# A fused attention and feed-forward kernel: score products in runs, maxima of two banks at once, one bank for three results

### What does this kernel compute?

```python
def xattn(q, k, v, gamma):            # q (8, 256, 512); 8 heads of 32 channels, 512 positions
    qk = einsum('bhdq,bhdl->bhql', qh, kh) / sqrt(32)
    return gamma * einsum('bhql,bhdl->bhdq', softmax(qk, axis=-1), vh)
def ffn(a, w, scale, scale1):         # rounds a*scale and w*scale1 to float8
    return einsum('bmk,kn->bmn', fp8(a * scale) / scale, fp8(w * scale1) / scale1)
x = x + tanh(g_xattn) * xattn(layernorm(x), ctx, ctx, gamma)
x = x + tanh(g_ffn) * ffn(layernorm(x), w, scale, scale1)
```

### Which lines change?

TensorE takes, twice a step, two transposed scores, four scores, two transposed scores, and then the other products: two chunks of o at once in each half of the even step, all sums in the first half of the odd step, and y in its second half. `ps_s` is one tensor of four banks, two groups of two, and one instruction of VectorE reduces a group. o, sums and y pass through one bank, `ps_acc`, and wait for each other's copies. The orders of ScalarE and VectorE follow; context tiles are loaded and split earlier, in a ring of five, and the loop begins two steps earlier.

```diff
...
 STEPS = TILES * HEADS_PER_TILE // PAIR
 CHUNKS = L // P
 UNITS = PAIR * CHUNKS
+
+BOTH = 2
+MAXIMA = UNITS // BOTH
 SLOTS = 2 * HEADS_PER_TILE
 
 BODY = SLOTS // PAIR
...
 
 
 
-FIRST_STEP, LAST_STEP = -6, STEPS + 10
+FIRST_STEP, LAST_STEP = -8, STEPS + 10
 LAST = TILES - 1
-C_RING = 4
+C_RING = 5
 
 FIRST_ROUNDED_BY_DVE = TILES - 3
 
...
         ones = sb("ones", [P, D])
 
         ps_st = [pb(f"ps_st{n}") for n in range(2)]
-        ps_s = [pb(f"ps_s{n}") for n in range(2)]
-        ps_o = pb("ps_o")
-        ps_den = pb("ps_den")
+        ps_s = es.enter_context(nc.psum_tensor("ps_s", [P, 2, BOTH, L], F32))
+
+        ps_acc = pb("ps_acc")
         ps_small = pb("ps_small")
-        ps_y = pb("ps_y")
 
         def x1_of(t):
 
             return x_res[:, t % 2, :] if in_place(t) else x1[:, t % 2, :]
-
-        def s_bank(s, u):
-
-            return (*ps_s, ps_o, ps_den)[u % 4] if s < 0 else ps_s[u % 2]
 
         def stacks_copied(eng, t):
 
...
                         sp.dma_start(inv_sb[:, t % 2, :], inv_rows[0:P:SUM_STEP, t % 2, :].unsqueeze(1).to_broadcast(
                             [P // SUM_STEP, SUM_STEP, L])).then_inc(inv_broadcast, DMA)
 
-                def load():
+                def load_c():
+
+                    t = (s + 8) // 2
+                    if even and runs(t, TILES):
+                        upto(sp, k_hi_ready, t - C_RING + 1)
+                        upto(sp, k_lo_ready, t - C_RING + 1)
+                        upto(sp, v_t_ready, t - C_RING + 1)
+                        sp.dma_start(c_in[:, t % C_RING, :], c_t[t, :, :]).then_inc(c_loaded[t % C_RING], DMA)
+
+                def load_x():
 
                     t = (s + 6) // 2
                     if even and runs(t, TILES):
                         upto(sp, q_lo_ready, t - 1)
                         sp.dma_start(x_in[:, t % 2, :], x_t[t, :, :]).then_inc(x_loaded[t % 2], DMA)
-                        upto(sp, k_hi_ready, t - C_RING + 1)
-                        upto(sp, k_lo_ready, t - C_RING + 1)
-                        upto(sp, v_t_ready, t - C_RING + 1)
-                        sp.dma_start(c_in[:, t % C_RING, :], c_t[t, :, :]).then_inc(c_loaded[t % C_RING], DMA)
 
                 def load_residual():
                     t = (s - 4) // 2
...
                 gather_sums()
                 stack_head(1)
                 broadcast_sums()
-                load()
+                load_x()
+                load_c()
                 load_residual()
                 store()
 
...
 
             def step(s):
                 even = s % 2 == 0
-                if s == FIRST_STEP + 2:
+                if s == FIRST_STEP + 4:
                     constants()
 
                 t = (s - 6) // 2
...
                 even = s % 2 == 0
 
                 def save_attention():
-                    t = (s - 4) // 2
-                    if even and runs(t, TILES):
+                    t = (s - 3) // 2
+                    if not even and runs(t, TILES):
                         upto(act, pv_done, t + 1)
                         upto(act, x1_ready, t - 1)
-                        nc.scalar.copy(o_sb[:, t % 2, :], ps_o[:]).then_inc(o_saved, 1)
+                        nc.scalar.copy(o_sb[:, t % 2, :], ps_acc[:]).then_inc(o_saved, 1)
 
                 def save_sums():
                     t = (s - 3) // 2
...
                         upto(act, sums_done, t + 1)
 
                         upto(act, den_spread, DMA * t)
-                        nc.scalar.copy(den_sb[:], ps_den[:]).then_inc(den_saved, 1)
+                        nc.scalar.copy(den_sb[:], ps_acc[:]).then_inc(den_saved, 1)
 
                 def save_max_rows():
                     n = s + 1
...
                         nc.scalar.copy(max_rows[:, n % 2, :], ps_small[0:UNITS, 0:P]).then_inc(max_rows_ready, 1)
 
                 def split_k():
-                    t = (s + 5) // 2
-                    if not even and runs(t, TILES):
+                    t = (s + 6) // 2
+                    if even and runs(t, TILES):
                         upto(act, c_loaded[t % C_RING], DMA * (t // C_RING + 1))
                         stacks_copied(act, t - 2)
                         nc.scalar.copy(k_hi[:, t % 2, :], c_in[:, t % C_RING, :]).then_inc(k_hi_ready, 1)
...
                         t = s // 2
                         if u == 0:
 
-                            upto(act, pv_done, t - 1)
+                            upto(act, sums_done, t - 1)
                         nc.scalar.activation(probs[:, t % 2, PAIR * (s % 2) + u // CHUNKS, u % CHUNKS, :],
                                              ps_st[u % 2][:], ACT.Exp, scale=SM_SCALE).then_inc(probs_ready, 1)
 
                 save_attention()
                 exponentials(0)
                 exponentials(1)
-                save_max_rows()
                 normalise_x()
                 normalise_x1()
                 exponentials(2)
                 exponentials(3)
+                save_max_rows()
                 split_q()
-                save_q8()
+                save_sums()
                 exponentials(4)
                 exponentials(5)
                 save_v()
-                save_sums()
+                save_q8()
                 exponentials(6)
                 exponentials(7)
                 split_k()
...
             def step(s):
                 even = s % 2 == 0
 
-                def maximum(u):
+                def maximum(g):
                     n = s + 2
                     if runs(n, STEPS):
-                        upto(dve, s_ready, UNITS * n + u + 1)
-                        if u == 0:
-
+                        upto(dve, s_ready, UNITS * n + BOTH * (g + 1))
+                        if g == 0:
                             upto(dve, max_t_ready, n - 1)
-                        nc.vector.tensor_reduce(neg_max[:, n % 2, u:u + 1], s_bank(s, u)[:], AX, ALU.max,
-                                                negate=True).then_inc(maxed, 1)
+                        nc.vector.tensor_reduce(neg_max[:, n % 2, BOTH * g:BOTH * (g + 1)], ps_s[:, g % 2, :, :], AX,
+                                                ALU.max, negate=True).then_inc(maxed, 1)
 
                 def sum_pair(j):
 
...
                         t = n // 2
                         upto(dve, probs_ready, UNITS * n + CHUNKS * j + 2)
 
-                        upto(dve, pv_done, t - 1)
+                        upto(dve, sums_done, t - 1)
                         h = PAIR * (n % 2) + j
                         nc.vector.tensor_tensor(pair_sums[:, t % 2, h, :], probs[:, t % 2, h, 0, :],
                                                 probs[:, t % 2, h, 1, :], ALU.add).then_inc(pairs_summed, 1)
...
                         upto(dve, y_ready, t + 1)
                         upto(dve, gain_ready, t + 1)
                         upto(dve, y_sb_free[t % 2], DMA * (t // 2 + 1))
-                        nc.vector.scalar_tensor_tensor(out=y_sb[:, t % 2, :], in0=ps_y[:], scalar=ffn_gain[:, t % 2, :],
+                        nc.vector.scalar_tensor_tensor(out=y_sb[:, t % 2, :], in0=ps_acc[:], scalar=ffn_gain[:, t % 2, :],
                                                        in1=x1_of(t), op0=ALU.mult,
                                                        op1=ALU.add).then_inc(y_added, 1)
 
                 if s == -4:
                     low_halves_of_first()
 
-                maximum(0)
-                maximum(1)
-                add_product()
-                if s == STEPS + 3:
-                    finish_last()
-                invert_sums()
-                if not even:
+                if even:
+                    add_product()
+                    maximum(0)
                     sum_pair(0)
-                maximum(2)
-                maximum(3)
-                if even:
+                    round_weights(s, 0)
+                    maximum(1)
+                    measure_x1()
+                    round_weights(s, 1)
+                    maximum(2)
+                    moments_of_x1()
+                    sum_pair(1)
+                    maximum(3)
+                    if s == STEPS + 2:
+                        finish_last()
+                else:
+                    maximum(0)
+                    invert_sums()
                     sum_pair(0)
-                round_weights(s, 0)
-                powers_of_two()
-                maximum(4)
-                maximum(5)
-                measure_x1()
-                round_weights(s, 1)
-                magic_numbers()
-                measure_x()
-                maximum(6)
-                moments_of_x1()
-                moments_of_x()
-                maximum(7)
-                gain_of_rows()
-                sum_pair(1)
-                if s == STEPS + 1:
-                    invert_last()
-                round_to_float8()
+                    round_weights(s, 0)
+                    maximum(1)
+                    powers_of_two()
+                    round_weights(s, 1)
```

(110 more changed lines are left out.)

### What does the profiler show before the change?

The page is one execution under the profiler, slowest core; times in us unless marked ns, Lnnn a source line. Parts: engine busy times, 40 slices in busy tenths (PEclk is TensorE's granted clock), DMA queues, the critical chain, the costliest instruction groups (busy, mean ns, idle before and its releaser), DMA issues.

```text
span 331.8 us, 5714 instructions
## 1 busy us (share of the span) xinstructions
PE 295.1 (89%) x1683; PEld 126.9 (38%) x1696; DVE 292.8 (88%) x506; ACT 221.9 (67%) x426; POOL 186.2 (56%) x262
## 2 busy tenths in 40 slices
PE   0638899999999999999999999999999999998435
PEld 0325434334334444344444444434444344333111
DVE  3657998899998999999999999999999999946884
ACT  4107877868677868786878877786868675874230
POOL 2844092675666574839393929293847552557340
PEclk9999999999999999999999999999999999999855
DMA  3776644365656576574747565757575554142202
GB/s 126 181 235 153 176 94 135 85 179 131 190 133 194 136 212 146 163 188 126 210 118 209 137 213 126 211 129 211 129 217 133 159 133 115 37 105 68 67 32 97
DMA packets 32030, 48.42 MB, mean 146 GB/s; under 512 B 9088, under 2 KB 9344, under 8 KB 32000
## 3 DMA queue, kind: packets, MB, share of 16 engines
q1 hardware_dynamic: 31568, 47.01, 53.9%
q0 software_dynamic: 432, 1.05, 1.1%
HBM read 13.63 MB, written 4.19 MB: 54 GB/s over the span
## 4 chain that ended last, share of the span: by engine, by line
PE 79%; DVE 9%; issue 3%; DMA 3%; SPq 2%; ACT 2%; POOL 1%; POOLq 0%
PE ps_st L836 20%; PE ps_o L861 18%; PE ps_s L849 17%; PE ps_den L867 13%; PE ps_y L946 4%; DVE neg_max L653 4%; PE ps_small L914 3%; SPq L300 2%; DMA stack<-max_rows 2%; PE ps_small L905 2%; PE ps_small L929 2%; DVE pair_sums L665 1%; ACT q_t L560 1%; DMA x_in<-in_x 1%; DVE stats L681 1%
## 5 line engine op out<-in xcount | busy, mean ns | idle before, releaser
L653 DVE TENSOR_REDUCE neg_max<-ps_s 128x1 f32<-128x512 f32 x248 | 162.9, 699 | 17.8 <-PE ps_s L849 16.5
L570 ACT ACTIVATE probs<-ps_st 128x512 f32<-128x512 f32 x256 | 139.2, 593 | 34.0 <-PE ps_st L836 32.1
L849 PE MATMUL ps_s<-stack 96*128 96x512 f32 x248 | 104.6, 425 | 19.0 <-DMA stack<-halves 16.5
L836 PE MATMUL ps_st<-stack 97*128 97x512 f32 x256 | 114.5, 452 | 0.9 <-DMA stack<-max_rows 0.9
L861 PE MATMUL ps_o<-probs,v_t 128*32 128x512 f32 x512 | 68.0, 604 | 0.9 <-ACT o_sb L500 0.8
L836 PEld LDWEIGHTS ps_st<-stack 97*128 97x128 f32 x256 | 48.8, 193 | 50.0 <-issue 26.5
L849 PEld LDWEIGHTS ps_s<-stack 96*128 96x128 f32 x248 | 48.5, 197 | 37.0 <-issue 14.7
L665 DVE TENSOR_TENSOR pair_sums<-probs 128x512 f32<-128x512 f32 x64 | 62.3, 973 | 0.0
L456 POOL TENSOR_TENSOR z<-z,magic 128x512 f32<-128x512 f32 x13 | 16.7, 1281 | 67.4 <-DVE magic L758 67.4
L406 POOL TENSOR_TENSOR rstd<-moments,eps 128x1 f32<-128x1 f32 x32 | 11.8, 368 | 47.3 <-DVE moments L688 35.5
L867 PE MATMUL ps_den<-probs,ones 128*32 128x512 f32 x256 | 33.9, 604 | 0.0
(11 more groups left out here) (83 smaller groups left out, 287.9 us busy)
## 6 DMA issues: line engine op xcount, KB each, us to landing
stack<-halves SPq DMA_DIRECT2D x192, 128.0 KB, 2.8
x_in<-in_x SPq DMA_DIRECT2D x16, 256.0 KB, 2.9
c_in<-in_ctx SPq DMA_DIRECT2D x16, 256.0 KB, 2.9
x_res<-in_x SPq DMA_DIRECT2D x16, 256.0 KB, 3.7
out_x<-y_sb SPq DMA_DIRECT2D x16, 256.0 KB, 3.8
inv_sb<-inv_rows SPq DMA_DIRECT2D x15, 256.0 KB, 3.5
w_f<-in_L_ffn_input POOLq DMA_DIRECT2D x1, 1024.0 KB, 7.0
stack<-max_rows SPq DMA_DIRECT2D x32, 4.0 KB
```

The source lines that it names most:

```text
L570: nc.scalar.activation(probs[:, t % 2, PAIR * (s % 2) + u // CHUNKS, u % CHUNKS, :], ps_st[u % 2][:], ACT.Exp, scale=SM_SCALE).then_inc(pr ...
L653: nc.vector.tensor_reduce(neg_max[:, n % 2, u:u + 1], s_bank(s, u)[:], AX, ALU.max, negate=True).then_inc(maxed, 1)
L836: nc.tensor.matmul(ps_st[u % 2][:], k_stack[0:ONES_ROW + 1, slot, c * P:(c + 1) * P], q_stack[0:ONES_ROW + 1, slot, :], start=True, stop=T ...
L849: nc.tensor.matmul(s_bank(s, u)[:], q_stack[0:ONES_ROW, slot, c * P:(c + 1) * P], k_stack[0:ONES_ROW, slot, :], start=True, stop=True).the ...
```

### What were the times without the change?

| | |
|---|---|
| profiled execution | 333.57 us |
| its span in the profile | 331.8 us |
| TensorE busy | 295.1 us (89%) |
| VectorE busy | 292.8 us (88%) |
| ScalarE busy | 221.9 us (67%) |
| GpSimd busy | 186.2 us (56%) |
| 160 to 200 us: TensorE / VectorE / ScalarE busy | 39.77 / 38.93 / 31.39 us |
| VectorE, maxima (L653) | x248, 162.9 us, mean 699 ns |
| VectorE, pair sums (L665) | x64, 62.3 us, mean 973 ns |
| TensorE, `ps_s` (L849) and `ps_st` (L836) | x248 and x256, mean 425 and 452 ns |
| granted TensorE clock, mean | 0.972 of full speed |

### What was expected?

The prediction took TensorE and VectorE to bound the middle together: both lose 0.7 us of 17 a tile, at most 11 us in all, almost half given back, leaving 6 to 7 us, hence 327 us, range 319 to 337.

### Did it help?

Run time went up by 13.2%.

The changed kernel takes 378.11 us (median of four, 375.57 to 381.08) against 334.03 us for the kernel before beside it: ratio 1.1324, 95% interval 1.1225 to 1.1424. The span of the profiled execution grows from 331.8 to 377.5 us.

What follows compares the result with a forecast made beforehand.

Steps and rivals of the forecast that it cites:

- Both engines bound the middle, so both must become shorter: Middle, 160 to 200 us: TensorE busy 39.77 of 40 us, VectorE 38.93, so a gain needs both shortened.
- TensorE saves about 0.8 us a tile, as seven groups of narrow products become three: TensorE, middle: each group costs 0.19 us for the change of kind; four fewer groups save about 0.8 us a tile.
- VectorE saves 0.7 us a tile in eight double maxima: VectorE, middle: eight fewer instructions a tile, each with an estimated fixed part of 0.09 us, save about 0.7 us.
- Almost half of the 11 us is given back, by the one bank and ScalarE's 0.6 us copy of the sums: Middle: TensorE waits for ScalarE's copies out of the shared bank; exponentials behind the sums come 0.6 us later.
- the 11 us: Whole kernel: the most that both engines' saving of 0.7 us of 17 a tile could bring in all.
- 6 to 7 us over sixteen tiles: Whole kernel: the net gain expected after almost half of at most 11 us is given back.
- The strongest way to the other side, about 339 us: Middle: late max rows delay GpSimd's normalised o; VectorE's statistics wait about 0.4 us a tile, besides the bank's handovers.
- Fill and drain stay about as long: Start and end of the kernel: their length was expected to stay about the same.

### Why was the prediction wrong?

The forecast was 327 us, with 319 to 337 as the range; measured were 378.11.

**The main cause of the outcome** is two waits of ScalarE in each tile of two steps, which hold back exponentials and with them TensorE. One stands at the rounding of k, the copy into `k_hi` (2.76 us in the tile from 152 us on): the change does it one step earlier, while the last transfers that read the old `k_hi` are still queued behind the max rows (the transposed maxima), which the change also copies later. The other stands at the normalisation of x (3.24 us in that tile): the moments, and the rounding numbers that GpSimd works off ahead of them, stand in VectorE's order behind a maximum of scores that TensorE makes only after a run of sums. The second wait lengthens the first, since the max rows are copied behind that normalisation. With both all but removed by small reorderings (max rows transposed and copied early, rounding numbers and moments ahead of that maximum), and everything else of the change kept, the two waits fell from 19.0 and 29.5 us to 2.2 and 1.9 us between 80 and 280 us, a tile from 20.95 to 17.03 us and the kernel from 378.11 to 339.68 us. The early max rows alone gave 353.51 us, the moments and rounding numbers ahead alone 351.84.

**Point by point:**

- *Both engines bound the middle, so both must become shorter.* Right before the change (TensorE 199.2 us busy from 80 to 280 us, VectorE 193.8), but the sum went on as if they stayed full. After it they were busy 170.6 and 148.2 us.
- *TensorE saves about 0.8 us a tile, as seven groups of narrow products become three.* The mechanism holds: sixteen products of o with nothing between them hold TensorE for 1.85 us (150.46 to 152.31), two groups of 0.99 before, and that without the 0.19 us of the changes of kind which two separate groups pay each. With both waits removed TensorE was busy 16.5 us a tile in place of 17.3 (193.75 of 200 us at 17.03 us a tile, 199.19 at 17.40): the 0.8 us are there.
- *VectorE saves 0.7 us a tile in eight double maxima.* Right in kind, a little too much: a double maximum takes a slot of 1.14 us (149.70 to 150.84), two single ones took 1.20. That is 0.06 in place of 0.09 us, or 0.5 us a tile. The Trainium skill (VectorE: DVE Perf Modes, section "The perf-mode tier table") gives `tensor_reduce` only the plain mode; the trace agrees, with 0.54 us more for 512 elements more.
- *Almost half of the 11 us is given back, by the one bank and ScalarE's 0.6 us copy of the sums.* This is the step that failed. In the middle the bank costs TensorE nothing that its waits show: without the two waits of ScalarE, TensorE waited 0.8 us for exponentials and 4.7 us for maxima in 200 us, and never for a copy out of the bank (in the last tiles 1.9 us in three waits). What was given back, and far more, came from a place that the sum had no term for, the new positions in the in-order streams of ScalarE, VectorE and the queue: 39 us over eleven tiles. With both waits removed a tile is 0.37 us shorter than before the change, about the 0.4 us that 6 to 7 us over sixteen tiles come to; that is luck in part, as it is TensorE's waits for maxima (0.4 us a tile) that give back half there, and not the bank.
- *The strongest way to the other side, about 339 us: late max rows delay the inverted sums, GpSimd's normalised o and with it VectorE's statistics, 0.4 us a tile.* The late max rows did cost time, but on another path. The statistics waited 18.4 us in ten waits from 80 to 280 us; with the max rows early and nothing else changed they still waited 20.2 us in eleven, and with the rounding numbers and moments ahead 1.5 us, so their wait came from VectorE's order and not from the late rows. These cost their time through the rounding of k: with them early alone the kernel came down by 24.6 us.
- *Fill and drain stay about as long.* They grew by 2.2 and 4.5 us (the second counted from the twelfth tile on). In the order with both waits removed they grew by 5.5 and 5.1 us, and this is why it stays, at 339.68 us, 1.4% above the kernel before although its tiles are shorter. The cause of this stays open.

**In some tiles the clock added to it.** From 152 to 156 us TensorE was busy 2.13 of 4 us, and its granted clock then fell to 0.50, the lower level of 1.2 GHz, in the middle of the sums. Stretches of the changed kernel (stretch, its length, busy us and instructions of PE, PEld, DVE, ACT, POOL, granted clock, DMA share, GB/s):

```profile
152.00:156.00 4.00, 2.13 (x11) 1.23 (x7) 3.49 (x5) 1.83 (x4) 1.12 (x4) 1.00 0.89 233
...
157.00:158.00 1.00, 1.00 (x8) 0.14 (x6) 1.00 (x3) 1.00 (x3) 0.00 (x0) 0.72 1.00 356
158.00:159.00 1.00, 1.00 (x12) 0.35 (x8) 0.19 (x1) 0.04 (x1) 0.00 (x0) 0.50 0.57 164
```

The sums of that tile took 4.41 us (156.85 to 161.26); with the max rows copied early they took 2.71 (146.39 to 149.10). So the pause behind the wait at the rounding of k cost this tile another 1.7 us. This is not so in every tile: of the nine runs of sums between 80 and 280 us three took 4.14 to 4.41 us, and six took 2.71, one of them right behind the longest pause of all (2.24 us, up to 179.12). That makes 4.8 us in 200. From 80 to 280 us the granted clock was 0.97 after the change, and 1.00 with each of the three edits that alone removed this wait (k rounded one step later, max rows early, second head of the stack issued first). The Trainium skill (TensorE: Matmul & The Clock Gate, section "What's actually happening") says that the clock follows how busy TensorE has been; this trace agrees.

### What carries over to other kernels?

Where every engine has a fixed order, an instruction that only moves within its stream is part of the cost of a change: for each one, look up what it waits for, when that comes at its new place, and what stands behind it in the same stream. Two engines at 97% and more of a stretch say what the best case is, not that the work fits: there was no slack for a wait of 3 us on ScalarE, which was busy only three quarters of the time. When a change with a sound mechanism loses, cut the span at an instruction that comes once a tile, and then try each wait of the engine that feeds the bottleneck by itself.

### What I had not expected of the hardware

- A pause of TensorE can be paid twice: 1.86 us of idle time, and then sums at half clock, 4.41 us in place of 2.71. It need not be: three of nine tiles paid it, and the one with the longest pause, 2.24 us, did not.
- VectorE's pair sums became cheaper without being touched: 973 ns in the mean before, 781 after. With GpSimd idle one takes 0.68 us, as the one at 159.20 us before the change; the one at 152.11 us, beside GpSimd's addition to x and its subtraction for k, took 1.39. GpSimd was busy 124 us of the 200 from 80 to 280 us before and 109 after. The gain went in part with the waits: with the rounding numbers and moments ahead a pair sum took 944 ns, and with the max rows early as well 856, beside a GpSimd that was busy 128 us of 200. So GpSimd's busy share alone does not tell it; which of its instructions meet the pair sums in each order was not taken apart. The Trainium skill (SBUF — State Buffer, section "Who interferes with whom") says that a VectorE instruction with two inputs in SBUF contends with GpSimd's reads and `tensor_reduce` does not; the trace agrees, since the maxima kept their slot of 0.60 us beside GpSimd (153.42 to 154.62, two of them).
